# First feed-forward stage: every expert over all tokens, against experts over tiles of their own tokens

## What was changed

Feed-forward 0 is rewritten. The shared expert still runs over all tokens in four groups. The routed part works in two sets, group 0 and groups 1 to 3. A token gets for each of its two experts a row number in a DRAM buffer that has one region per expert (a running count by matmuls with a triangular and an all-ones matrix). GpSimd scatters the normed tokens to these rows by indirect DMA, 128 rows each. A table then says for 15 and 31 tiles of 128 rows which rows and which expert they are; a fixed number of tiles runs, enough for any routing. Each tile is loaded, transposed, split, multiplied with the weights of the expert whose number is read into a register, passed through SiLU, transposed, multiplied again, and stored in a second DRAM buffer. GpSimd gathers the two rows of each token from there, those of groups 1 to 3 during the first group of attention 1, and VectorE adds them to the residual with their shares. The four DRAM buffers (23 MB together) are filled with zeros at the start from ScalarE's queue. The weight loads of feed-forward 1 and the last two context loads come later in SyncE's queue.

```diff
+SETS0 = ((0, TILES), (TILES, GROUPS * TILES))
+SETTILES0 = tuple(-(-(hi - lo) * P * K0 // P) + E0 - 1 for lo, hi in SETS0)
+REGION0 = tuple((hi - lo) * P for lo, hi in SETS0)
+ROWS0 = (6144, 16384)
+XRING, YRING = 6, 4
+TURN_B_SLOT, ADD0_SLOT, LN_SLOT = 9, 30, 38
+GATHER_STEP, ADD_STEPS = 1, {1: 11, 2: 19, 3: 29}
...
+    rows_in = [nc.dram_tensor(f"rows_in{i}", [n, D], F32).ap() for i, n in enumerate(ROWS0)]
+    rows_out = [nc.dram_tensor(f"rows_out{i}", [n, D], F32).ap() for i, n in enumerate(ROWS0)]
+    lower, ones = sb("lower", [P, P], BF16), sb("ones", [P, P], BF16)
+    slot_i = sb("slot_i", [P, GROUPS * TILES * K0], I32)
+    share = sb("share", [P, GROUPS * TILES, K0])
+    tile_row, tile_expert = (sb(n, [P, sum(SETTILES0)], I32) for n in ("tile_row", "tile_expert"))
+    zeros = sb("zeros", [P, 4 * D])
...
+        def tile_at(i):
+            return sp.value_load(tile_row[0:1, i:i + 1], min_val=0, max_val=ROWS0[set_of_tile[i]] - P)
+        def load_tile(i):
+            if i >= XRING:
+                sp.wait_ge(f0.x_turned, i - XRING + 1)
+            sp.dma_start(x_tile[:, i % XRING, :], rows_in[set_of_tile[i]][bass.ds(tile_at(i), P), :])\
+              .then_inc(f0.loaded[i % XRING], 16)
+        def store_tile(i):
+            sp.wait_ge(f0.tile_out, i + 1)
+            sp.dma_start(rows_out[set_of_tile[i]][bass.ds(tile_at(i), P), :], y_tile[:, i % YRING, :])\
+              .then_inc(f0.y_stored[i % YRING], 16)
+        first = 0
+        sp.wait_ge(f0.cleared, 64)
+        for i, n in enumerate(SETTILES0):
+            sp.wait_ge(f0.table, i + 1)
+            sp.wait_ge(f0.scattered[i], 16 * K0 * (SETS0[i][1] - SETS0[i][0]))
+            for j in range(first, first + XRING - 1):
+                load_tile(j)
+            for j in range(first, first + n):
+                if j + XRING - 1 < first + n:
+                    load_tile(j + XRING - 1)
+                store_tile(j)
+            first += n
...
+                if att is att1 and it == 0 and GATHER_STEP <= step < GATHER_STEP + (GROUPS - 1) * TILES * K0:
+                    gather(TILES * K0 + step - GATHER_STEP)
...
+        def scatter(n):
+            g, rest = divmod(n, TILES * K0)
+            pool.indirect_dma_start(
+                rows_in[int(g > 0)], bass.IndirectOffsetOnAxis(ap=slot_i[:, n:n + 1], axis=0),
+                rows_of(sems["ffn0"], g)[:, rest // K0, :], None).then_inc(sems["ffn0"].scattered[int(g > 0)], 16)
+        def gather(n):
+            g, rest = divmod(n, TILES * K0)
+            if g >= 2 and rest == 0:
+                pool.wait_ge(sems["ffn0"].added, g - 1)
+            pool.indirect_dma_start(
+                gathered[:, g % 2, rest, :], None, rows_out[int(g > 0)],
+                bass.IndirectOffsetOnAxis(ap=slot_i[:, n:n + 1], axis=0)).then_inc(sems["ffn0"].gathered[g], 16)
+        def stored_to(s, n):
+            for j in range(n - YRING, n):
+                pool.wait_ge(s.y_stored[j % YRING], 16 * (j // YRING + 1))
         def ffn0(nxt):
+            s = sems["ffn0"]
...
+            ln(s, 2)
+            ln(s, 3)
+            pool.wait_ge(s.cleared, 64)
+            pool.wait_ge(s.slots, 1)
+            for n in range(TILES * K0):
+                scatter(n)
             pool.wait_ge(w_attn1_in, 16 * 4)
             for i in range(3):
                 split(att1.s, i, [(wqkv1[:, i, :], wqkv1_split[:, i, 0, :], wqkv1_split[:, i, 1, :])])
-            ln_ahead(sems["ffn0"], nxt)
+            pool.wait_ge(s.slots, 2)
+            for n in range(TILES * K0, GROUPS * TILES * K0):
+                scatter(n)
+            pool.wait_ge(att1.s.w_split, 3)
+            stored_to(s, SETTILES0[0])
+            for n in range(TILES * K0):
+                gather(n)
+            ln(nxt, 0)
+            stored_to(s, NTILES0)
...
+            def positions(i, b):
+                lo, hi = SETS0[i]
+                n = hi - lo
+                pe.wait_ge(s.chosen, i + 1)
+                out = bank[b]
+                pe.matmul(out[:, 0:n * E0], lower[:, :], mask_b[:, lo:hi, :].rearrange("p t e -> p (t e)"),
+                          start=True, stop=False, skip_group_check=True)
+                for t in range(n - 1):
+                    left = n - 1 - t
+                    pe.matmul(out[:, (t + 1) * E0:n * E0], ones[:, :],
+                              mask_b[:, lo + t:lo + t + 1, :].to_broadcast([P, left, E0]),
+                              start=False, stop=(t == n - 2), skip_group_check=True)
+                for t in range(n):
+                    ins = pe.matmul(out[:, 2 * P:2 * P + E0], ones[:, :], mask_b[:, lo + t, :],
+                                    start=(t == 0), stop=(t == n - 1), skip_group_check=True)
+                ins.then_inc(s.counted, 1)
+            def turn_tile(i):
+                pe.wait_ge(s.loaded[i % XRING], 16 * (i // XRING + 1))
+                if i >= 1:
+                    pe.wait_ge(s.tile_low, i)
+                pe.transpose(bank[7][:, 0:P], x_tile[:, i % XRING, :], ident[:, :]).then_inc(s.x_turned, 1)
+            def tile_up(i):
+                pe.wait_ge(s.tile_low, i + 1)
+                if i >= 2:
+                    pe.wait_ge(s.tile_silu, i - 1)
+                mine = bass.ds(pe.value_load(tile_expert[0:1, i:i + 1], min_val=1, max_val=E0), 1)
+                high, low = (w1_split[:, mine, half, :].rearrange("p e i -> p (e i)") for half in range(2))
+                pe.matmul(bank[i % 2][:, :], x_pair[:, i % 2, 0, :], high, start=True, stop=False)
+                pe.matmul(bank[i % 2][:, :], x_pair[:, i % 2, 0, :], low, start=False, stop=False)
+                pe.matmul(bank[i % 2][:, :], x_pair[:, i % 2, 1, :], high, start=False, stop=True).then_inc(s.tile_up, 1)
+            def turn_hidden(i):
+                pe.wait_ge(s.tile_silu, i + 1)
+                if i >= 2:
+                    pe.wait_ge(s.tile_hid, i - 1)
+                for c in range(C0):
+                    ins = pe.transpose(bank[2 + i % 2][:, c * P:(c + 1) * P], h_tile[:, i % 2, c * P:(c + 1) * P],
+                                       ident[:, :])
+                ins.then_inc(s.h_turned, 1)
+            def tile_down(i):
+                pe.wait_ge(s.tile_hid, i + 1)
+                if i >= 2:
+                    pe.wait_ge(s.tile_out, i - 1)
+                mine = bass.ds(pe.value_load(tile_expert[0:1, i:i + 1], min_val=1, max_val=E0), 1)
+                for c in range(C0):
+                    ins = pe.matmul(bank[4 + i % 2][:, 0:D], h_turned[:, i % 2, c, :],
+                                    w2[:, mine, c, :].rearrange("p e d -> p (e d)"), start=(c == 0), stop=(c == C0 - 1))
+                ins.then_inc(s.tile_down, 1)
             pe.wait_ge(w_ffn0_in, 48)
-            router(s, 6, wr0[:, :], E0, 0)
-            pe.wait_ge(att0.s.group_done, FIRST + GROUPS)
-            for_groups(pe, s, nxt, body)
+            route(0)
+            shared_up(0)
+            pe.wait_ge(att0.s.group_done, GROUPS)
+            turn_rows(1)
+            shared_down(0)
+            route(1)
+            shared_up(1)
+            turn_rows(2)
+            shared_down(1)
+            positions(0, 3)
+            route(2)
+            shared_up(2)
+            turn_rows(3)
+            shared_down(2)
+            route(3)
+            shared_up(3)
+            shared_down(3)
+            pe.wait_ge(s.xnT_ready, 4)
+            pe.wait_ge(s.w_split, 1 + E0)
+            pe.wait_ge(s.table, 1)
+            pe.wait_ge(s.silu, GROUPS * C0)
+            pe.wait_ge(s.summed, GROUPS)
+            for first, end in ranges0:
+                turn_tile(first)
+                turn_tile(first + 1)
+                if first:
+                    pe.wait_ge(s.table, 2)
+                tile_up(first)
+                for i in range(first, end):
+                    if i == TURN_B_SLOT:
+                        pe.wait_ge(s.logits_out, GROUPS)
+                        positions(1, 6)
+                    if i == LN_SLOT:
+                        ln(nxt, 6, 0)
+                    if i + 2 < end:
+                        turn_tile(i + 2)
+                    if i + 1 < end:
+                        tile_up(i + 1)
+                    turn_hidden(i)
+                    if i > first:
+                        tile_down(i - 1)
+                tile_down(end - 1)
...
+            def high_part(i):
+                act.wait_ge(s.x_turned, i + 1)
+                if i >= 2:
+                    act.wait_ge(s.tile_up, i - 1)
+                act.activation(x_pair[:, i % 2, 0, :], bank[7][:, 0:P], ACT.Copy).then_inc(s.tile_high, 1)
+            def silu(i):
+                act.wait_ge(s.tile_up, i + 1)
+                if i >= 2:
+                    act.wait_ge(s.h_turned, i - 1)
+                act.activation(h_tile[:, i % 2, :], bank[i % 2][:, :], ACT.Silu).then_inc(s.tile_silu, 1)
+            def y_out(i):
+                act.wait_ge(s.tile_down, i + 1)
+                if i >= YRING:
```

(231 more changed lines are left out.)

171 lines of the change are left out of this document (131 added, 40 removed).

## What the kernel has to compute

```python
E, TOP_K, H, I = 8, 2, 128, 512
flat = hidden_states.reshape(-1, H)                      # 2048 tokens, layer norm applied before
shared_out = jax.nn.silu(flat @ w1_shared) @ w2_shared
routing_weights = jax.nn.softmax(flat @ w_router, axis=-1)
topk_w, topk_idx = jax.lax.top_k(routing_weights, TOP_K)
topk_w = topk_w / jnp.sum(topk_w, axis=-1, keepdims=True)
cw = jnp.einsum('tk,tke->te', topk_w, jax.nn.one_hot(topk_idx, E))
for e in range(E):
    expert_out = jax.nn.silu(flat @ w1_routed[e]) @ w2_routed[e]
    routed_out = routed_out + cw[:, e:e + 1] * expert_out
total = shared_out + routed_out                          # times tanh(g_ffn[0]), added to the residual
```

## Baseline

| | us |
|---|---|
| time, median of 3 runs | 1103.22 (1096.82 to 1103.67) |
| the profiled execution, time | 1101.71 |
| its span | 1099.9 |
| TensorE busy | 990.8 (90%) |
| VectorE busy | 712.7 (65%) |
| ScalarE busy | 567.4 (52%) |
| GpSimd busy | 384.8 (35%) |
| TensorE's share of the chain that ended last | 73% |

### One profiled run, no edit

The page is one execution under the profiler, slowest core; times in us unless marked ns, Lnnn a source line. Parts: engine busy times, 40 slices in busy tenths (PEclk is TensorE's granted clock), DMA queues, the critical chain, the costliest instruction groups (busy, mean ns, idle before and its releaser), DMA issues.

```text
span 1099.9 us, 21195 instructions
## 1 busy us (share of the span) xinstructions
PE 990.8 (90%) x7288; PEld 790.8 (72%) x7288; DVE 712.7 (65%) x2722; ACT 567.4 (52%) x1565; POOL 384.8 (35%) x515
## 2 busy tenths in 40 slices
PE   4788888979999999999799899899778999999997
PEld 1455555658899999997577577577567888878886
DVE  2698787885232323327986886877875866758665
ACT  4898797974434343438665575566613223232221
POOL 3778686865600000202653643643725000000000
PEclk9699797989999999999999899899989999999999
DMA  7000000001000000000000000500000000000000
GB/s 265 20 2 11 1 33 1 2 1 69 1 1 1 1 1 1 1 1 11 1 2 1 11 2 1 205 1 2 1 1 1 1 11 1 1 11 1 11 1 10
DMA packets 10041, 19.26 MB, mean 18 GB/s; under 512 B 2512, under 2 KB 7632, under 8 KB 9168
## 3 DMA queue, kind: packets, MB, share of 16 engines
q1 hardware_dynamic: 9936, 17.91, 4.6%
HBM read 16.86 MB, written 1.05 MB: 16 GB/s over the span
## 4 chain that ended last, share of the span: by engine, by line
PE 73%; DVE 19%; issue 4%; ACT 2%; POOL 1%; DMA 0%; SPq 0%; DVEq 0%; ACTq 0%
PE bank L798 11%; PE bank L594 9%; PE bank L595 8%; PE bank L596 8%; PE bank L692 7%; PE bank L706 7%; DVE p L1227 5%; PE bank L860 4%; PE bank L765 3%; PE bank L865 3%; PE bank L731 3%; PE bank L645 3%; PE bank L723 2%; DVE acc L1330 2%; DVE den L1216 1%
## 5 line engine op out<-in xcount | busy, mean ns | idle before, releaser
L483 POOL TENSOR_TENSOR p<-p,rden 128x512 f32<-128x512 f32 (+2 forms) x384 | 255.9, 689 | 212.0 <-DVE rden L1219 211.7
L959 ACT ACTIVATE p<-p,nmax 128x256 f32<-128x256 f32 (+1 forms) x512 | 241.0, 478 | 66.0 <-DVE nmax L1227 65.9
L1330 DVE SCALAR_TENSOR_TENSOR acc<-bank,combine,acc 128x128 f32<-128x128 f32 x384 | 108.2, 343 | 169.9 <-PE bank L798 119.1
L1227 DVE CUSTOM_DVE_ANT_0 p<-bank,mask 128x256 f32<-128x256 f32 (+1 forms) x512 | 174.5, 378 | 5.5 <-issue 5.5
L1042 ACT ACTIVATE silu<-bank 128x512 f32<-128x512 f32 x108 | 64.4, 598 | 182.4 <-PE bank L596 182.1
L706 PE MATMUL bank<-ident,p 128*128 128x128 f32 x896 | 149.7, 299 | 7.9 <-issue 6.0
L1009 ACT ACTIVATE hidden<-bank 128x512 f32<-128x512 f32 x144 | 84.8, 598 | 106.7 <-PE bank L596 100.3
L706 PEld LDWEIGHTS bank<-ident,p 128*128 128x128 f32 x896 | 110.3, 151 | 40.1 <-issue 22.9
L798 PEld LDWEIGHTS bank<-w,hidden 128*128 128x128 f32 x1152 | 134.0, 192 | 2.7
L798 PE MATMUL bank<-w,hidden 128*128 128x128 f32 x1152 | 134.2, 275 | 0.0
L467 POOL TENSOR_TENSOR rstd<-vareps,minus_half 128x4 f32<-128x4 f32 x16 | 16.2, 1013 | 326.4 <-DVE vareps L1087 326.4
(11 more groups left out here) (154 smaller groups left out, 1742.3 us busy)
## 6 DMA issues: line engine op xcount, KB each, us to landing
w<-in_w SPq DMA_DIRECT2D x2, 2304.0 KB, 13.2
ctxT<-in_ctxT SPq DMA_DIRECT2D x8, 256.0 KB, 3.4
wgate<-in_wgate SPq DMA_DIRECT2D x1, 1728.0 KB, 8.4
wup<-in_wup SPq DMA_DIRECT2D x1, 1728.0 KB, 12.0
wdown<-in_wdown SPq DMA_DIRECT2D x1, 1728.0 KB, 15.2
wqkv<-in_wqkv SPq DMA_DIRECT2D x1, 1536.0 KB, 6.5
out<-resid SPq DMA_DIRECT2D x4, 256.0 KB, 2.3
resid<-in_x SPq DMA_DIRECT2D x1, 768.0 KB, 6.2
```

What stands on the lines that cost most here:

```text
L483: ins = pool.tensor_tensor(pn, pn, inv, ALU.mult)
L959: act.activation(pn, pn, ACT.Exp, bias=nmax[:, n % ITEMS, qt:qt + 1], scale=-1.0, accum_out=den[:, n % ITEMS, qt:qt + 1]).then_inc(s.exped, 1)
L1227: ins = dve.tensor_tensor_reduce(att.p[:, n % att.pbuf, lo:lo + wd], src[:, lo:lo + wd], mask, -1.0, -2 * NEG, ALU.add, ALU.min, accum_out ...
L1330: ins = dve.scalar_tensor_tensor(out=acc[:, t, :], in0=bank[b][:, t * D:(t + 1) * D], scalar=combine[:, t, out - 1:out], in1=acc[:, t, :], ...
```

## On the chip

The kernel now needs 3.2% more time.

The changed kernel takes 1136.6 us (median of 4 runs, 1133.95 to 1138.06) against 1101.52 us of the kernel before (4 runs, the three of the first table and one more). The ratio is 1.0322, 95% interval 1.028 to 1.0364: 3.2% slower.

A forecast was written before the change was run, and what follows sets the result against it. TensorE was taken to bound the first feed-forward stage; 147 + 38 + 20 + 13 = 218 against 235 us, 17 us less, or 36 with cheaper tiles. Taking 30 gave 1073 us, range 1025 to 1130.

The forecast's parts named there:

- The fill was priced as contention: At the start: clearing 23 MB of DRAM collides with the first loads, already moving 246 GB/s, and costs 5 us.
- The rewritten stage: Feed-forward 0: 147 us for tiles, 38 for the shared part and 20 of stall, against 235 us before.
- Tiles: Feed-forward 0: 46 tiles of 128 tokens at a guessed 3.2 us each, 147 us.
- the 2.5 us of bare matrix work: Per tile on TensorE: 3 up matmuls (0.7 us), 8 down records (0.93) and 5 transposes at 0.17 us each.
- The strongest way to slower: Feed-forward 0: register loads and the long chain hold tiles to 4.5 us, stage 265 us, kernel near 1140; slower 0.25.
- Shared expert: Feed-forward 0: one shared expert over all tokens, 26 us of products; 38 us with layer norms and routing.
- Gap: Ahead of tiles 15 to 45: GpSimd's 24 scatters, 1.2 us each, behind routing from tile 9, stall about 20 us.
- Attention 1: Second attention: GpSimd also issues 24 gathers and VectorE has 24 pairs of adds, together 8 us.
- a tile might be cheaper: Feed-forward 0: a tile at 2.8 us instead of 3.2 would make the saving 36 us instead of 17.

## Review

### Why the prediction was wrong

**The main cause of the slower kernel: the zero fill of the DRAM buffers was issued from ScalarE's queue at the start.** Its four issues hold ScalarE from 3.10 to 51.55 us, and the first product of attention 0 moves from 11.34 to 53.66 us, 42.3 us later. The fill alone, put into the kernel before at the same place, took it to 1144.41 us from 1099.96. The changed kernel with the same fill issued from SyncE's queue at 32.56 us took 1093.99 us, against 1136.6 with the fill on ScalarE. That is 0.5% faster than the 1099.96 us of the kernel before.

- **The fill was priced as contention, and that is the step that failed.** The prediction gave it 5 us, for 23 MB that would collide with the first loads at 246 GB/s already moving. The term measured 42.3 us, and nearly all of it for another reason. The collision that was feared is there and small: the tokens are turned at 12.36 us instead of 9.49, 2.9 us late. Later the traffic costs nothing that shows: issued from SyncE, the fill lands between 32.56 and 93 us beside attention 0, which takes 245.9 us against 247.5 before. The time lies in the issue: the two transfers of 8192 KB kept ScalarE's sequencer for 9.27 and 34.75 us. The prediction asked what the bytes would collide with, and not which engine's instructions stood behind them.
- **The rewritten stage came out as predicted in total.** It was put at 205 us (147 for the tiles, 38 for the shared expert, 20 for the gap) against 235; it took 204.7 against 233.9. The parts were less exact, and the total fits by luck, because their errors cancel:
  - Tiles: 3.2 us each was guessed. Tiles 0 to 14 took 50.0 us (3.3 each), with the second set's routing in between, tiles 15 to 45 took 89.2 (2.9 each), 139 us in all.
  - In the steady part a tile took 2.54 us, nearly the 2.5 us of bare matrix work, as the timeline of the kernel after shows: the first record of each tile's up product (L990) comes every 2.5 us. Its weight load has 0.36 to 0.38 us of idle time ahead that nothing in the profile releases; the expert's number is read into a register there, which is the likely reason, not a tested one.

```profile
442.44 0.49 PE L990 MATMUL bank<-w_split,x_pair 128*128 x1
...
443.67 1.09 PE L1009 MATMUL bank<-w,h_turned 128*128 x8
...
445.01 0.49 PE L990 MATMUL bank<-w_split,x_pair 128*128 x1
...
447.54 0.49 PE L990 MATMUL bank<-w_split,x_pair 128*128 x1
```

  - The strongest way to slower, register loads that hold every tile to 4.5 us, did not happen. The kernel became slower in another way, with nearly the time that this way had (1140 us).
  - Shared expert: 38 us predicted, 50.8 measured for 26 us of bare products. Its groups wait for the layer norm of the next one, which now queues with the routing on VectorE: one wait of TensorE for the normed tokens was 5.68 us. Another, of 4.44 us, was for ScalarE's first SiLU, which stood behind the router's softmax.
  - Gap: 20 us predicted at 1.2 us a scatter, 14.7 measured. A scatter (an indirect DMA of 128 rows) occupies GpSimd for 0.96 us with 0.30 us between two, 1.26 us each. The last of the 24 leaves at 410.04, lands 2.24 us later, and the first tile's load lands 1.79 us after its issue at 413.06:

```profile
408.78 0.96 POOL L662 DMA_INDIRECT rows_in<-xn_more,slot_i  x1 [0.30 <-issue]
410.04 0.96 POOL L662 DMA_INDIRECT rows_in<-xn_more,slot_i  x1 [0.31 <-issue]
...
413.06 5.93 SPq L531 DMA_DIRECT2D x_tile<-rows_in  x6
...
414.89 0.18 PEld L982 LDWEIGHTS bank<-ident,x_tile 128*128 128x128 f32 x1 [14.88 <-DMA x_tile<-rows_in]
```

- **Attention 1 was mis-sized: 8 us predicted, 21.6 measured.** The gathers and adds were seen (as 24 pairs of adds, where there are 24 adds) and priced too low. With the fill on SyncE and without the gathers and adds of groups 1 to 3, the first group is 13.7 us shorter, and the kernel takes 1081.0 instead of 1093.99 us. Not seen was GpSimd's wait, ahead of the split of the first context, for the last stored tile. The waits of the kernel after, 505 to 605 us, have it as the longest:

```profile
POOL ctx_split L618 <- DMA rows_out<-y_tile: 39.9, 1, 39.9
...
PE bank L841 <- DVE nmax L1499: 13.7, 7, 3.3
...
PEld bank L743 <- POOL ctx_split L620: 5.4, 1, 5.4
```

  The last line is what it costs TensorE directly. The line in the middle is TensorE's wait for VectorE's pass over the scores, which the kernel before has at 5.2 us in the same part (500 to 600 us):

```profile
PE bank L692 <- DVE nmax L1227: 5.2, 7, 1.5
```

  It is 5.8 us again without the gathers and adds. After GpSimd's wait the granted clock is low too: matmuls of 512 columns, issued 0.23 us apart at 504 us, are 0.43 us apart right after TensorE has stood idle for 4.96 us (510.55 and 510.98): the lower of its two levels, 1.2 GHz against 2.4. With the fill on SyncE and GpSimd's wait moved behind the split, the first group took 112.8 instead of 121.3 us in its profiled execution. The kernel took 1091.67 instead of 1093.99 us, a difference that is not clear of the noise.
- **The sum.** Predicted: 5 for the fill, 8 for attention 1, -30 for the stage, -17 in all, taken as -30 in the stated time because a tile might be cheaper. (A tile at 2.8 us gives 35 by these terms, not 36.) Measured in the spans: +42.3, +21.6, -29.2, -1.8 and -0.7, which is +32.2. With the fill at its measured price the prediction's own terms give +20, slower by more than 1%.

The prediction had the right direction for the rewritten stage, too small a price for attention 1, and missed on the side job at the start. The profile before gave little warning: all its loads stood on SyncE's queue, which had nothing else to do, and the longest issue in its first 14 us took 2.71 us, most of the others 0.43.

### What to carry to other kernels

Put a large transfer on the queue of an engine that has nothing to do behind it, and price the issue as time of that engine: 23 MB held ScalarE for 48.4 us, and the same bytes on SyncE after the urgent loads cost nothing that shows. Look at side jobs of a change (fills, set-up, clean-up) as carefully as at its core, and ask of every DMA which engine's next instruction stands behind it. When tokens are sorted to experts, the matrix work does fall (233.9 to 204.7 us for the stage here), but a wait put before work that does not need it, and gathers moved under the next stage, give much of it back (21.6 us, of which 13.0 are shown in the kernel's time to be the gathers and adds). With the fill on SyncE the whole change is worth 0.5%.

### What the runs showed of the hardware that was not expected

- How long an issue holds its sequencer does not follow from its own size alone. Two equal transfers of 8192 KB took 9.27 and 34.75 us to issue on ScalarE, 7.88 and 20.80 us on SyncE some 30 us later, beside fewer other loads. This would fit a queue that takes only a limited amount until some of it is worked off; that was not tested.
- Small issues take longer while much is under way. SyncE's small loads that took 0.43 to 0.47 us to issue in the kernel before took 1.26 to 1.83 us between 4.61 and 23 us in the kernel after, while ScalarE was issuing the fill. It need not be the other queue: in the kernel before SyncE needed 1.51 and 1.16 us for two loads of a few KB right behind its own loads of 2304 KB, with nothing on ScalarE's queue.
- Weights chosen by a register are cheap on TensorE: a tile with two such reads, three 512-column products, eight records of the down product and five transposes took 2.54 us in the steady part, at most 0.36 to 0.38 us of it idle ahead of the up product.
